# A sandwich-norm transformer block on eight cores: background passes spread over other steps

### Which function is being tuned?

```python
# x: (4, 4096, 4096) float32; both weight matrices 4096 x 4096
x = x + layernorm(layernorm(x) @ weight.T + bias)            # kinds "A" steps
u = layernorm(x)
logits = u @ W_router.T                                      # 8 experts, top 2
w = top-2 softmax weights, normalised to sum 1
h = einsum('td,erd->ter', u, lora_A)                         # 8 experts of rank 16
lora = einsum('ter,eor,te->to', h, lora_B, w) * 2.0
x = x + layernorm(u @ W_base.T + b_base + lora)              # kinds "F" steps
```

### Which lines change?

In stages 0 to 2 the first pass of a chunk takes 12 steps (one or two groups a step) in place of 8 (two a step): steps 1 to 12 for the first chunk, 14 to 25 for the second. The statistics are formed in steps 13 and 26 in place of 9 and 18. The second pass of the first chunk goes two groups a step in steps 14 to 21, beside the second chunk's first pass; that of the second chunk goes four groups a step in steps 26 to 29. H stands at step 30 in place of 27. The diff also brings code that its constants leave off (SCR_A and SCR_F are 0 and FOLD is False): a kept bf16 copy of some weights, another beginning, and a running number k of a unit, which here equals its block oc. Two small HBM tensors, one small tile and some semaphores are allocated for it and not used. Its core:

```diff
-HPOS = 27
+HPOS = 30
 SKEW = 8
+SCR_A = 0
+SCR_F = 0
+FOLD = False
+PA = 12
+FIN_A = PA + 1
+FIN_B = 2 * PA + 2
+P2A = list(range(14, 22))
...
         def pass1(s, ls):
 
             a, b = BG[s]
-            if 1 <= ls <= 8:
-                return [(a, 2 * (ls - 1)), (a, 2 * ls - 1)]
-            if 10 <= ls <= 17:
-                return [(b, 2 * (ls - 10)), (b, 2 * ls - 19)]
+            if 1 <= ls <= PA:
+                return [(a, g) for g in range(NG * (ls - 1) // PA, NG * ls // PA)]
+            if FIN_A < ls < FIN_B:
+                q = ls - FIN_A
+                return [(b, g) for g in range(NG * (q - 1) // PA, NG * q // PA)]
             return []
 
         def pass2(s, ls):
             a, b = BG[s]
-            if ls == 9:
-                return [(a, g) for g in range(4)]
-            if 18 <= ls <= 21:
-                return [(b, 4 * (ls - 18) + g) for g in range(4)]
-            if 22 <= ls <= 24:
-                return [(a, 4 * (ls - 21) + g) for g in range(4)]
+            if ls in P2A:
+                k = P2A.index(ls)
+                return [(a, g) for g in range(NG * k // len(P2A), NG * (k + 1) // len(P2A))]
+            if FIN_B <= ls < FIN_B + 4:
+                return [(b, 4 * (ls - FIN_B) + g) for g in range(4)]
             return []
...
-                        if ls == 9:
+                        if ls == FIN_A:
                             stats(s, "x" if s == 0 else "y", BG[s][0])
-                        if ls == 18:
+                        if ls == FIN_B:
                             stats(s, "x" if s == 0 else "y", BG[s][1])
```

More of the change, by code:

```diff
@@ L34, in build_steps, with stage @@
     steps = []
-    def stage(s, kind, pair, lora_pair):
+    def stage(s, kind, order, pair, lora_pair):
         ls = 0
-        for oc in range(OC):
-            if lora_pair is not None and oc == HPOS:
+        for oc in order:
+            if lora_pair is not None and ls == HPOS:
                 steps.append((s, ls, "H", 0, lora_pair))
@@ L43, in stage @@
             ls += 1
-    stage(0, "A", (0, 1), None)
-    stage(1, "A", (2, 3), (0, 1))
-    stage(2, "F", (0, 1), (2, 3))
+    plain = list(range(OC))
+    stage(0, "A", plain, (0, 1), None)
+    stage(1, "A", plain[OC - SCR_A:] + plain[:OC - SCR_A], (2, 3), (0, 1))
+    stage(2, "F", plain, (0, 1), (2, 3))
     ls = 0
@@ L60, with build_units @@
 NSTEP = len(STEPS)
[L61 to L67, removed]
+def build_units():
+    units = [[] for _ in STEPS]
+    of, place, n = {}, {}, 0
+    for i, (s, ls, kind, oc, chunks) in enumerate(STEPS):
+        if kind == "H":
+            continue
+        pairs = [(c, oc) for c in chunks]
+        if FOLD and i < 2:
+            pairs = [(i, 0), (i, 1)]
+        for c, o in pairs:
+            k = place.get((kind, c), 0)
+            place[(kind, c)] = k + 1
+            units[i].append((n, c, o, k))
+            of[(kind, c, k)] = n
+            n += 1
+    return units, of
+UNITS, UNIT_OF = build_units()
 UNITS_BY = [sum(len(u) for u in UNITS[:i + 1]) for i in range(NSTEP)]
 H_BY = [sum(1 for st in STEPS[:i + 1] if st[2] == "H") for i in range(NSTEP)]
+FIRST = 2 if FOLD else 0
 BG = {0: (2, 3), 1: (0, 1), 2: (2, 3), 3: (0, 1)}
@@ L84, in build_nc @@
     zd = nc.dram_tensor("zd", [2, 4, NG, 128, G2], BF16, kind="Internal").ap()
+    wsA = nc.dram_tensor("wsA", [max(SCR_A, 1), 2, 128, 2048], BF16, kind="Internal").ap()
+    wsF = nc.dram_tensor("wsF", [max(SCR_F, 1), 2, 128, 2176], BF16, kind="Internal").ap()
     with ExitStack() as _es:
@@ L122, in build_nc @@
         el = sb("el", [128, 64], F32)
+        wsn = sb("wsn", [128, 2], F32)
         m1 = sb("m1", [128, 8], F32)
@@ L136, in build_nc @@
         w_half = sem("w_half")
+        w_kept = sems("w_kept", NW)
         h_mm = sem("h_mm")
@@ L152, in build_nc @@
         ln_ok = sem("ln_ok")
+        ws_pe = sem("ws_pe")
+        ws_a = sem("ws_a")
+        fix_ok = sem("fix_ok")
         ib_ok = sem("ib_ok")
@@ L238, in build_nc, with kept @@
                     LEFT.append((4, c, g))
+        def kept(i):
+            s, ls, kind, oc, chunks = STEPS[i]
+            return s == 0 and oc >= OC - SCR_A or kind == "F" and s == 2 and oc >= OC - SCR_F
+        KEPT_BY = {}
+        for i in range(NSTEP):
+            for j in (2 * i, 2 * i + 1):
+                KEPT_BY[j] = (KEPT_BY.get(j - NW, 0)) + kept(i)
         def tensor_program(t):
@@ L277, in head_stats, with head_raw @@
                     m.then_inc(hd_pe, 1)
+            def head_raw(c):
+                p = c % 2
+                for g in range(NG):
+                    n = SQ[(-1, c, g)]
+                    if g % 2 == 0:
+                        t.wait_ge(ux_in[c][g // 2], 16)
+                    for k in (2 * g, 2 * g + 1):
+                        for o in range(2):
+                            j = 2 * o + k // 16
+                            if c == 0 and k % 16 == 0:
+                                t.wait_ge(w_in[j], 16)
+                            m = t.matmul(P[2 * c + o][:],
+                                         W[j][:, k % 16 * 128:(k % 16 + 1) * 128], col(U[c], k),
+                                         start=(k == 0), stop=(k == KT - 1))
+                            if c == 1 and k == 15:
+                                m.then_inc(w_half, 1)
+                            if k == KT - 1:
+                                m.then_inc(mm_unit, 1)
+                    t.wait_ge(bg_a, n + 1)
+                    for j in range(2):
+                        k = 2 * g + j
+                        t.matmul(psM[p][:], onesb[:], col(U[c], k),
+                                 start=(k == 0), stop=(k == KT - 1))
+                        m = t.matmul(psE[p][:], onesb[:], col(sqb[n % NQ], j),
+                                     start=(k == 0), stop=(k == KT - 1))
+                    m.then_inc(hd_pe, 1)
+                    if c == 1 and g == 5:
+                        t.wait_ge(st_a, 1)
+                        for o in range(2):
+                            for k in range(KT):
+                                m = t.matmul(psM[0][:, o:o + 1],
+                                             W[2 * o + k // 16][:, k % 16 * 128:
+                                                                (k % 16 + 1) * 128],
+                                             onesb[:, 0:1], start=(k == 0), stop=(k == KT - 1))
+                        m.then_inc(ws_pe, 1)
             def half(i, kh, chunk_no):
@@ L290, in half @@
                         t.wait_ge(z_ev, n - 3)
-                if chunk_no == 0 or i == 0:
+                if chunk_no == 0 or i == FIRST:
                     t.wait_ge(w_in[j % NW], 16 * (j // NW + 1))
@@ L294, in half @@
                     k = 16 * kh + q
-                    if i == 0 and k % 2 == 0:
+                    if i == FIRST and k % 2 == 0:
                         t.wait_ge(u_ok, NG * c + k // 2 + 1)
@@ L333, in tensor_program @@
             t.wait_ge(c_v, 3)
-            head_stats(0)
-            for i in range(NSTEP):
-                s, ls, kind, oc, chunks = STEPS[i]
[L337 to L342, removed]
+            if FOLD:
+                head_raw(0)
+                head_raw(1)
+            else:
+                head_stats(0)
+            for i in range(FIRST, NSTEP):
+                s, ls, kind, oc, chunks = STEPS[i]
+                if i == FIRST:
+                    half(i, 0, 0)
+                    half(i, 1, 0)
+                    if not FOLD:
+                        head_stats(1)
+                    half(i, 0, 1)
+                    half(i, 1, 1)
                     continue
@@ L391, in accumulate, with unit_sums @@
                     held(v.tensor_add(tgt, tgt, src))
-            def unit_sums(n, c, oc, stage):
+            def unit_sums(n, c, oc, k, stage):
                 p = c % 2
-                z = col(U[c - 2], oc) if stage == 3 else col(zst[p][(oc // 2) % 2], oc % 2)
+                z = col(U[c - 2], oc) if stage == 3 else col(zst[p][(k // 2) % 2], k % 2)
                 v.wait_ge(z_ev, n + 1)
                 settle()
-                accumulate(accS[p][:], z, oc == 0)
-                if oc == 0:
+                accumulate(accS[p][:], z, k == 0)
+                if k == 0:
                     v.tensor_copy(accQ[p][:], sqe[n % 4][:]).then_inc(acc_ok, 1)
@@ L437, in square_sums, with unfold @@
                 v.wait_ge(bgq_ok, n + 1 - 2 * NG)
+            def unfold(n, c, o):
+                v.wait_ge(mm_unit, n + 1)
+                v.wait_ge(ws_a, 1)
+                held(v.scalar_tensor_tensor(P[n][:], mb[c][:], wsn[:, o:o + 1], P[n][:],
+                                            ALU.mult, ALU.add))
+                settle()
+                v.tensor_mul(P[n][:], P[n][:], ib[c][:]).then_inc(fix_ok, 1)
             def normalise(c, g):
@@ L484, in vector_program @@
                 for g in range(NG):
+                    if FOLD and g == 8 * (1 - c):
+                        unfold(2 * c, c, 0)
```

(82 more changed lines are left out.)

### What does the profiler show before the change?

The page is one execution under the profiler, slowest core; times in us unless marked ns, Lnnn a source line. Parts: engine busy times, 40 slices in busy tenths (PEclk is TensorE's granted clock), DMA queues, the critical chain, the costliest instruction groups (busy, mean ns, idle before and its releaser), DMA issues.

```text
span 2160.9 us, 25525 instructions; the slowest of 8 cores (2135.5 to 2160.9 us)
## 1 busy us (share of the span) xinstructions
PE 1955.0 (90%) x9160; PEld 867.3 (40%) x9160; DVE 997.5 (46%) x1457; ACT 554.5 (26%) x781; POOL 163.4 (8%) x313
## 2 busy tenths in 40 slices
PE   5799999999997987999999898899999999999930
PEld 1144444444443433445443343344544444444410
DVE  2545555521456556631145655652114444511366
ACT  4333332111333334111133333311122111111110
POOL 2011010000000000000000000000000000001100
PEclk8699999999998998999999899899999999999965
DMA  9467765555899897554589899655458999948988
GB/s 157 78 123 133 130 127 89 96 98 93 183 233 245 170 225 191 90 97 79 98 207 236 210 211 229 164 100 102 73 123 203 242 246 241 229 79 141 197 275 285
DMA packets 109278, 352.63 MB, mean 163 GB/s; under 512 B 12384, under 2 KB 12384, under 8 KB 109152
## 3 DMA queue, kind: packets, MB, share of 16 engines
q0 software_dynamic: 44496, 166.38, 48.3%
q1 hardware_dynamic: 64656, 184.61, 26.0%
HBM read 425.03 MB, written 92.27 MB: 239 GB/s over the span
## 4 chain that ended last, share of the span: by engine, by line
PE 62%; DMA 22%; DVE 8%; ACT 3%; issue 3%; SPq 1%; DVEq 0%; POOL 0%; ACTq 0%; POOLq 0%
PE P_ L297 58%; DMA zr_<-zd 15%; DMA xr_<-yd 4%; DVE xr_ L422 3%; ACT sqb_ L600 2%; PE psE_ L297 1%; DMA out<-xr_ 1%; DMA U_<-xT 1%; DVE U_ L442 1%; DVE zr_ L419 1%; DVE U_ L440 1%; DVE zr_ L417 1%; DMA yd<-xr_ 1%; PE P_ L308 1%; SPq L701 1%
## 5 line engine op out<-in xcount | busy, mean ns | idle before, releaser
L297 PE MATMUL P_<-U_,w_ 128*128 128x512 bf16 x8192 | 1839.2, 385 | 67.8 <-ACT sqe_ L588 40.4
L297 PEld LDWEIGHTS P_<-U_,w_ 128*128 128x128 bf16 x8192 | 805.1, 99 | 1085.8 <-issue 151.6
L391 DVE TENSOR_TENSOR accS_<-accS_,zst_ 128x512 f32<-128x512 f32 x186 | 128.5, 691 | 490.4 <-ACT sqe_ L588 489.2
L587 ACT ACTIVATE zst_<-P_,bis 128x512 bf16<-128x512 f32 x192 | 131.2, 683 | 617.4 <-PE P_ L297 442.4
L417 DVE TENSOR_TENSOR zr_<-zr_,mb_ 128x1024 bf16<-128x1024 bf16 x96 | 66.4, 691 | 265.6 <-DMA zr_<-zd 265.1
L588 ACT ACTIVATE sqe_<-P_,bis 128x512 bf16<-128x512 f32 x256 | 174.3, 681 | 0.0
L404 DVE TENSOR_TENSOR accQ_<-accQ_,sqe_ 128x512 f32<-128x512 f32 x248 | 169.8, 685 | 0.0
L624 ACT CAST U_<-xr_ 128x1024 bf16<-128x1024 f32 x64 | 66.9, 1045 | 355.8 <-DVE xr_ L422 355.8
L665 POOL DMA_DIRECT2D w_<-wF x144 | 76.0, 528 | 921.0 <-PE P_ L297 447.2
L587 ACT ACTIVATE U_<-P_,bis 128x512 bf16<-128x512 f32 x64 | 44.0, 687 | 375.1 <-PE P_ L308 328.8
L662 POOL DMA_DIRECT2D w_<-wA x128 | 68.0, 533 | 935.6 <-PE P_ L297 915.5
(11 more groups left out here) (66 smaller groups left out, 418.2 us busy)
## 6 DMA issues: line engine op xcount, KB each, us to landing
w_<-wF POOLq DMA_DIRECT2D x144, 544.0 KB, 8.4
w_<-wA POOLq DMA_DIRECT2D x128, 512.0 KB, 5.6
xr_<-xT SPq DMA_DIRECT2D x64, 512.0 KB, 10.2
yd<-xr_ SPq DMA_DIRECT2D x64, 512.0 KB, 7.7
xr_<-yd SPq DMA_DIRECT2D x64, 512.0 KB, 8.4
out<-xr_ SPq DMA_DIRECT2D x64, 512.0 KB, 6.3
zd<-zst_ SPq DMA_DIRECT2D x96, 256.0 KB, 5.4
zr_<-zd SPq DMA_DIRECT2D x96, 256.0 KB, 11.2
```

The source lines that it names most:

```text
L297: m = t.matmul(bank[:], wt[:, q * 128:(q + 1) * 128], col(U[c], k), start=(k == 0), stop=(k == KT - 1 and kind != "F"))
L391: held(v.tensor_add(tgt, tgt, src))
L587: a.activation(z, P[n % 4][:], AF.Identity, bias=b)
```

### How fast was the old version?

| | |
|---|---|
| time, median of 3 runs | 2166.72 us (2160.01 to 2166.83) |
| the profiled execution: its time, span of its slowest core | 2162.45 us, 2160.9 us |
| spans of the eight cores | 2135.5 to 2160.9 us |
| mean granted clock of the cores | 0.945 to 0.949 |
| PE (matmul) busy | 1955.0 us, 90% |
| VectorE, ScalarE busy | 997.5 us (46%), 554.5 us (26%) |
| DMA: moved, mean rate | 352.63 MB, 163 GB/s |
| chain that ended last | PE 62%, DMA 22%, VectorE 8%, ACT 3% |

### Faster or slower?

Run time went down by 4.5%.

The changed kernel takes 2068.73 us (median), the kernel before 2166.77 us beside it: ratio 0.9554, 95% interval 0.9521 to 0.9587. The profiled execution took 2070.79 us with a span of 2069.2 us; the cores' spans are 2060.4 to 2069.2 us, their granted clocks 0.962 to 0.964.

A forecast was written before the change was run, and what follows sets the result against it. TensorE bounds the kernel except in the first background pass of stages 1 and 2. Of 107 us lost there, some 7 stay and 20 are left for stalls: about 80 gained, 2,166 to 2,085 us (2,062 to 2,125, 8 in 10).

The forecast's parts named there:

- The path: In stages 1 and 2 TensorE waits for ScalarE's evacuation and VectorE's bgQ; ScalarE waits 164 us for VectorE's ring sum.
- The loss to be had: In the first passes of stages 1 and 2, 107 us lost (58 and 49), some 7 of which stay.
- The residual: 20 us left for stalls in two-group steps, at the statistics and at the LoRA step.
- The traffic: In the first pass 8 steps want 284 GB/s where 243 are carried; 12 steps want 220, so it should fit.
- Stage 0 and the LoRA step: Stage 0 loses nothing and should not change; the LoRA step, with no spare step, shares the 20 us for stalls.
- The other side: Ring latency, not bytes, holds up each step: 24 steps a stage lose 2.5 to 3 us, about 2,210 us; slower 0.05.

### Why was the prediction right?

The main cause of the measured gain is that the first pass's ring traffic (the loads of x and of the spilled product, and the store of their sum) is spread over 12 steps a chunk, so that ring and weights together fit into what the DMA transfers carry in a step. Stages 1 and 2, where that pass runs, fell from 1061.9 to 959.6 us. With the pass put back to 8 steps a chunk and the rest of the change kept, they took 1062.1 us and the kernel as long as before (ratio 0.9997). And the kernel before, with its 8 steps a chunk, came down to 960.6 us in these stages both when its ring moved only half of its columns and when its weight loads brought only a quarter of theirs.

*The path.* The prediction read it as: late ring loads hold VectorE, VectorE holds ScalarE, ScalarE's late evacuation and late squares hold TensorE. Before, TensorE waited 40.4 us for evacuation and 32.5 us for the squares in the two stages (total us, times, longest); after, for neither:
```profile
PE P_ L297 <- ACT sqe_ L588: 40.4, 15, 5.7
PE psE_ L252 <- DVE bgQ L436: 32.5, 4, 9.7
```
The rest of the 102.3 us, 29 us by difference, is an estimate of what the lower clock around these waits cost; the granted clock of the passes rose from 0.92 and 0.93 to 1.00. VectorE, which was forecast to have about 11 us of work in the fullest steps and so to keep up, was busy 77.1 of the 111 us from 743 to 854 us, 9.5 us a step.

*The loss to be had.* 107 us were counted as lost on the slowest core, 7 of them as the statistics' own matmuls that stay. That left 100; 102.3 came back in the two stages.

*The residual.* 20 us were left for stalls that would remain in two-group steps, at the statistics and at the LoRA step. This term was mis-sized: TensorE waited 0.5 us in all between 520 and 1500 us. It is why the time came out 16 us below the 2,085 us forecast.

*The traffic.* 220 GB/s were forecast for 12 steps a chunk, and 217 to 225 are in the four passes of the changed kernel (length, PE busy with its matmuls, granted clock, DMA share, GB/s):
```profile
590.00:730.00 140.00, 139.32 (x638) 1.00 0.94 217
770.00:900.00 130.00, 129.37 (x592) 1.00 0.96 224
1080.00:1200.00 120.00, 119.42 (x547) 1.00 0.94 225
1260.00:1390.00 130.00, 129.37 (x592) 1.00 0.93 217
```
(The 284 GB/s counted for 8 steps comes out as 282 from its own terms, and as 287 with the exact bytes; nothing hangs on it.) But the comparison with the 243 GB/s of a full stretch of stage 3 was of unlike mixes. The weights are float32 in HBM and bf16 in SBUF, and the profile's GB/s count them at their size in SBUF, while they cost more of the engines' time than ring bytes do (below). Counted by what HBM reads and writes, with 13.7 us a step, each kernel wants the following in a step of stage 1, worked out from the sizes of its transfers (2.10 MB of weights, 0.26 MB of spills, 1.31 MB for a whole ring group, 1.05 MB for a copy of 512 KB within HBM):

| kernel | MB a step | GB/s wanted | stages 1 + 2, us |
|---|---|---|---|
| 8 steps, a quarter of the weights | 3.4 | 249 | 960.6 |
| 8 steps, half the ring's bytes | 3.7 | 268 | 960.6 |
| 12 steps (the change) | 4.1 | 300 | 959.6 |
| 10 steps | 4.5 | 325 | 1016.4 |
| 8 steps (before) | 5.0 | 364 | 1061.9 |
| 12 steps and a copy within HBM | 5.5 | 402 | 1168.5 |

For this mix of loads and stores the limit lies between 300 and 325. The full stretches agree: at 10 steps a chunk 218 to 226 GB/s by the profile, about 300 with the weights counted as read; in stage 3, with another mix, 243, about 323. An estimate from it: with 300 as the ceiling the passes at 10 steps, at 8, and at 12 with the copy would take 46, 94 and 223 us longer than undisturbed (13.7 us times what is wanted above 300, as a share of 300, over 40, 32 and 48 steps), and their stages 1 and 2 took 57, 102 and 209 us longer than the changed kernel's. Counted at their size in SBUF, as the prediction did, 10 steps want 249 against 243 and would lose only 13 us. So the change fits by a narrow margin, where the prediction saw 220 against 243; and this is why 10 steps, thought to be at the edge, lost more than half of the gain.

*Stage 0 and the LoRA step.* Stage 0 was forecast to stay as it was, and does: stage 1 begins 3 us later on the slowest core, within the scatter of the eight (555.1 to 557.8 us before, 555.1 to 558.0 us after). The LoRA step, which was given a part of the 20 us, costs none of it: TensorE waits for nothing there.

*The other side.* A wait for each step through the ring's latency, which would have made 24 steps dearer than 16, is ruled out in that form: the 24 steps of the changed kernel show no such wait, and two groups a step, with the same hand-overs, cost nothing when the ring's columns were halved or the weights' quartered. What stays open: whether the 16 DMA engines or HBM behind them set the limit: the DMA share, taken from how long packets took, doesn't say which of the two they waited for. The full stretches differ by their mix, about 300, 323 and, in the first loads (below), 342 GB/s counted as read, and no run separates the two. The Trainium skill (DMA: Bandwidth & Descriptors, "Specifications") gives a limit of about 358 GB/s of HBM for a core; none of the full stretches named here reached it. A deeper ring, which would tell how much of the stall is landing time under load with only three buffers, was not tried.

### What carries over to other kernels?

Where a background stream stalls the main engine only in part of a stage, compare what a step wants with what a full stretch of the same mix carries, and count a converted transfer at its size in HBM and a copy within HBM as a read and a write. If it is over, spread the stream over more steps before adding buffers or engines: here a third less ring traffic a step (12 steps in place of 8) gave 4.5%, and a fifth less (10 steps) about half of that (ratio 0.9782, 0.9701 to 0.9862). An engine that looks fully busy beside full DMA may be running up a debt, so look at the next point where it needs the stream's last piece.

### What did the runs show of the hardware?

DMA share and GB/s don't go together. With the weight loads cut to a quarter of their columns, stretches of the passes moved 218 to 225 GB/s at a share of 0.82, in the changed kernel 217 to 225 GB/s at 0.93 to 0.96. The profile page's queues (packets, MB, share of 16 engines' span) of the changed kernel say why:
```profile
q0 software_dynamic: 44496, 166.38, 50.1%
q1 hardware_dynamic: 64656, 184.61, 27.4%
```
The first queue has the weights and chunk loads, cast from float32 to bf16 on the way: 0.30% of the span for each MB as the profile counts it. The second, without a cast, needs 0.15%. A converted MB thus takes about twice the engines' time, as if counted at its four bytes an element. The first loads of the kernel before, nearly all converted, agree: there the engines are full (share 1.04) at 171 GB/s by the profile, 342 as read.
```profile
20.00:70.00 50.00, 33.81 (x96) 0.73 1.04 171
```

With the first pass over 10 steps a chunk, TensorE came back after each of its four waits of 7 to 11 us at the statistics at the lower of its two clock levels, 1.2 GHz: the same pair of float32 matmuls took 2.04 us behind a wait of 10.23 us, with a granted clock of 0.50 from 885 to 890 us, and 1.12 us in the changed kernel, where there was no wait.
